# Constant matmuls in TensorE's waits, from the last attention units to the first expert tile

## What was changed

Matmuls of ones ahead of some of TensorE's waits.

`keep_warm(n)` issues `n` bf16 matmuls of a constant array of ones, 128 x 512 each, into `psQ`. Nobody reads the result. It is called ahead of the first window sum of units 12 to 15 (14 matmuls each), ahead of the logits of unit 14 (8), ahead of the transposes of unit 15 (12), ahead of its count (12), and once more (10) when the semaphores of all the scatters have arrived, before `stage4_pe`. Each call stands ahead of the wait of its stage.

```diff
--- before.py
+++ after.py
@@ -1409,6 +1409,8 @@
             pe.wait_ge(s_const, 16)
             pe.wait_ge(s_zero, 8)
 
+            APART = 8
+
             def turn_first(w, k):
                 if isinstance(w, int) and w == 0:
                     turn(w)
@@ -1456,8 +1458,17 @@
                 if not is_ahead(w):
                     qkv(w, k)
 
+            def keep_warm(n):
+                pe.wait_ge(s_qs, NU + 3)
+                for _ in range(n):
+                    nc.tensor.matmul(psQ[:, :], onesb[:, :],
+                                     onesb[:, :].rearrange("p (o m) -> p o m", o=1).to_broadcast([P, 4, P]),
+                                     start=True, stop=True)
+
             def window_sum(c):
                 def stage(u, k):
+                    if c == 0 and isinstance(u, int) and u > NU - APART + 3:
+                        keep_warm(14)
                     if c == 0:
                         need(pe, s_aT, u)
                     pe.wait_ge(s_wv, C * u + c + 1)
@@ -1485,6 +1496,8 @@
                 mm.then_inc(s_wo, 1)
 
             def turn_x2(u, k):
+                if isinstance(u, int) and u == NU - 1:
+                    keep_warm(12)
                 pe.wait_ge(s_xn2, u + 1)
                 need(pe, s_lgs, u)
                 pe.wait_ge(s_xT, min(u + APART + 1, NU) if isinstance(u, int) else u + APART + 1)
@@ -1494,6 +1507,8 @@
                 mm.then_inc(s_x2p, 1)
 
             def logits(u, k):
+                if isinstance(u, int) and u == NU - 2:
+                    keep_warm(8)
                 pe.wait_ge(s_x2T, u + 1)
                 for c in range(C):
                     for i in range(KC):
@@ -1525,11 +1542,13 @@
                     nc.tensor.matmul(psQd[:, 0:WH], ones1[:, :], crow[:, 1, :], start=True,
                                      stop=True).then_inc(s_cnp, 1)
 
-            APART = 8
             run_steps(pe, NU, [(0, turn_first), (1, qkv_ahead), (1, turn_then), (7, window_sum(0)), (9, turn_x2),
                                (7, window_sum(1)), (9, logits), (10, count_pairs), (7, out_product),
                                (1, qkv_then), (2, connect)], 2, NU)
 
+            for n in range(2):
+                pe.wait_ge(s_scat[n], 16 * TOPK * NT // 2)
+            keep_warm(10)
             stage4_pe(pe)
```

## The program it belongs to

```python
x = x + layernorm(attn(layernorm(x), wq, wk, wv, wo, bo, ...))   # 4 x 1024 rows of 256
x = x + layernorm(ffn(layernorm(x), gate, W1, b1, W2, b2))

# attn: 16 heads of 16, a window of 7 keys around each row
scores = einsum('bhld,bhlwd->bhlw', Q, Kw) / sqrt(16)
fw = softmax(scores) * conn              # conn: one weight for each head and window place
fw = fw / (fw.sum(-1) + 1e-9)
out = einsum('bhlw,bhlwd->bhld', fw, Vw)
return out @ wo.T + bo

# ffn: softmax gate over 8 experts, the two best, renormalised
h = relu(einsum('btd,edh->beth', x, W1) + b1)      # 256 -> 512
expert_out = einsum('beth,ehd->betd', h, W2) + b2  # 512 -> 256
out = einsum('bte,betd->btd', gate_topk, expert_out)
```

## Baseline

| | us |
|---|---|
| median of 3 runs | 643.99 |
| the profiled execution's own time | 643.43 |
| its span in the profile | 641.6 |
| PE busy | 520.7 (81%) |
| DVE busy | 466.3 (73%) |
| ACT busy | 331.4 (52%) |
| POOL busy | 344.5 (54%) |

### Its profile

The page is one execution under the profiler, slowest core; times in us unless marked ns, Lnnn a source line. Parts: engine busy times, 40 slices in busy tenths (PEclk is TensorE's granted clock), DMA queues, the critical chain, the costliest instruction groups (busy, mean ns, idle before and its releaser), DMA issues.

```text
span 641.6 us, 13500 instructions
## 1 busy us (share of the span) xinstructions
PE 520.7 (81%) x3792; PEld 488.0 (76%) x3793; DVE 466.3 (73%) x1055; ACT 331.4 (52%) x637; POOL 344.5 (54%) x370
## 2 busy tenths in 40 slices
PE   8999899999999677778305999999999999996000
PEld 3779699999998667777204999999999999996000
DVE  6488997989898989782383776676676676773593
ACT  1652444444544332322213867677677777772493
POOL 2114674688888888787770133434334344344194
PEclk9999999999999888877555999999999999999555
DMA  9436111121222122212293223223232232321893
GB/s 319 68 66 167 34 35 34 34 67 67 67 67 67 66 67 67 66 67 67 75 234 120 68 68 100 84 81 97 69 97 81 83 98 66 98 65 61 322 339 133
DMA packets 38907, 63.02 MB, mean 98 GB/s; under 512 B 9389, under 2 KB 27696, under 8 KB 38224
## 3 DMA queue, kind: packets, MB, share of 16 engines
q1 hardware_dynamic: 30240, 42.23, 22.2%
q0 software_dynamic: 6816, 18.69, 8.7%
q10 hardware_dynamic: 1808, 1.58, 1.1%
HBM read 34.12 MB, written 26.83 MB: 95 GB/s over the span
## 4 chain that ended last, share of the span: by engine, by line
PE 55%; POOL 17%; issue 9%; DVE 3%; DMA 3%; ACT 1%; SPq 0%; DVEq 0%; POOLq 0%; ACTq 0%
PE psC L1466 10%; POOL wval L711 7%; PE psC L686 6%; PE psC L691 6%; PE psC L687 6%; POOL rows_in L849 5%; PE psA L668 3%; PE psA L669 3%; PE psA L670 3%; PE psB L670 3%; PE psB L668 3%; PE psB L669 3%; PE psT L637 3%; PE psA L1437 2%; PE psT L1500 1%
## 5 line engine op out<-in xcount | busy, mean ns | idle before, releaser
L596 POOL DMA_INDIRECT rows_back<-ysb,K x78 | 92.9, 1191 | 164.6 <-DVE K L540 148.1
L1466 PE MATMUL psC<-con,wval 128*128 128x128 f32 x896 | 117.5, 294 | 23.9 <-POOL wval L711 23.9
L1466 PEld LDWEIGHTS psC<-con,wval 128*128 128x128 f32 x896 | 114.3, 210 | 26.5 <-issue 26.3
L711 POOL TENSOR_TENSOR wval<-fw,V 128x1792 f32<-128x1792 f32 x32 | 103.1, 3244 | 16.7 <-DVE fw L1035 13.3
L849 POOL DMA_INDIRECT rows_in<-Q,slots x64 | 66.8, 1043 | 24.9 <-issue 24.6
L686 PE MATMUL psC<-w2l,hTh 128*128 x312 | 77.3, 281 | 0.9 <-issue 0.9
L687 PE MATMUL psC<-w2h,hTh 128*128 x312 | 77.1, 280 | 0.0
L521 DVE TENSOR_TENSOR w1l<-w1r,w1h 128x1024 fp32r<-128x1024 f32 x39 | 47.8, 1225 | 30.7 <-issue 29.8
L983 DVE TENSOR_TENSOR prod<-psB,K 128x1792 f32<-128x1792 f32 x32 | 64.3, 2014 | 1.9 <-ACT psB L1318 0.9
L995 DVE TENSOR_REDUCE raw<-prod 128x112 f32<-128x1792 f32 x32 | 63.2, 1999 | 0.0
L686 PEld LDWEIGHTS psC<-w2l,hTh 128*128 128x128 f32 x312 | 58.8, 188 | 1.1 <-issue 1.1
(11 more groups left out here) (209 smaller groups left out, 1256.6 us busy)
## 6 DMA issues: line engine op xcount, KB each, us to landing
xg<-rows_in SPq DMA_DIRECT2D x39, 258.0 KB, 2.8
yp<-rows_back SPq DMA_DIRECT2D x16, 512.0 KB, 5.1
xs<-in_x SPq DMA_DIRECT2D x4, 1024.0 KB, 11.2
w1r<-in_w SPq DMA_DIRECT2D x8, 512.0 KB, 3.6
w2r<-in_w SPq DMA_DIRECT2D x8, 512.0 KB
out_x<-fin SPq DMA_DIRECT2D x8, 512.0 KB, 3.3
rows_in<-fill SPq DMA_DIRECT2D x11, 258.0 KB, 5.0
rows_back<-ysb,K POOLq DMA_INDIRECT x78, 2.7
```

The source lines that it names most:

```text
L596: nc.gpsimd.indirect_dma_start(rows_back, bass.IndirectOffsetOnAxis(ap=xid[:, k, b:b + 1], axis=0), ysb[:, k, b, :], None).then_inc(s_yst[ ...
L711: return on.tensor_tensor(wval[:, c, lo * D:hi * D].rearrange("p (a d) -> p a d", d=DH), fw[:, c, lo * H:hi * H].rearrange("p (a o) -> p a ...
L1466: mm = nc.tensor.matmul(psW[:, (i * C + c) * P:(i * C + c + 1) * P], wval[:, c, w * D + i * P:w * D + (i + 1) * P], ident, start=(w == 0), ...
```

## On the chip

Run time went down by 1.0%.

The kernel with the constant matmuls takes 637.31 us (median; 635.31 to 638.53) against 643.68 us before in the same comparison, a ratio of 0.9900 with a 95% interval of 0.9878 to 0.9922, 6.4 us less. The profiled execution took 638.53 us, its span is 636.7 us.

What follows compares the result with a forecast made beforehand. TensorE was taken to lack clock, not work, in the last four attention units. Attention 3.6 + 2.4 = 6.0 us plus 1.0 us at the first tile made 7.0 us; 6.0 taken off 643.99 left 638.0 us, range 635.2 to 642.2.

Steps and rivals of the forecast that it cites:

- TensorE lacked clock, not time: Last four attention units: TensorE waits for GpSimd's weighted values at clock 0.50; first window sum 6.01 us, second 3.29 us.
- each first sum should lose about 2.7 us: Last four attention units: 14 matmuls, 2.8 us, fit the 3.65 us wait and keep the clock high.
- the discount: Attention: GpSimd's in-order scatters hold back part of the next softmax, so the first three units get 1.2 us each.
- GpSimd's idle 2.68 us before the row statistics: Last attention unit: nearly all of this idle time should go, credited with 2.4 us.
- a later wait that might swallow it: After the summed gains of 7.0 us: a later wait may swallow one, so 6.0 us were taken off.
- The drain: After the last unit: GpSimd issues scatters back to back, so the fills there matter little.
- The first tile: Before the first expert tile: transposes perhaps 0.7 us later, hidden products 1.9 us less at full clock, net 1.0 us.
- The way in which it could have turned out slower: Attention and first tile: fills at 0.4 us each overrun waits, delaying four sums and the tile; 648 us, slower 0.08.

## Review

### Why the prediction was right, and which of its steps missed

The kernel was forecast at 638.0 us (635.2 to 642.2) and took 637.31 us, against 643.68 us for the kernel before in the same comparison. The main cause of the gain is TensorE's clock in the last four attention units, where constant matmuls (fills) in its waits kept the clock up for the first of a unit's two window sums. With the fills ahead of these first sums alone, the kernel took 638.51 us against 644.11 us, 5.6 us less, where the whole change gave 6.4 us; with all fills but these it took 641.27 us, 2.8 us less.

**What bounds attention there.** The forecast said that TensorE lacked clock, not time: it idled while GpSimd made the weighted values, the clock fell to 0.50, and the first sum took about 6 us where the second took 3.3 us. That was so. What counts is how long TensorE stands idle ahead of the sum, and not that there are matmuls in the wait: with 3 fills instead of 14, which left 3.00 to 4.18 us of idle time behind them, the sums took 4.99 to 6.30 us in the profiled execution, and the kernel took 641.68 us in the median, close to the 641.27 us without these fills. The Trainium skill ("TensorE: Matmul & The Clock Gate", section "HAM oscillation — how this bites in real kernels") describes this pattern, groups of matmuls with waits between them that each start at half rate. The trace of the kernel before agrees: behind waits of 3.65 to 4.82 us the four first sums took 5.40 to 6.27 us, the second ones 3.29 us.

**The step that failed: "each first sum should lose about 2.7 us".** Only two of the four did. The sums of units 12 to 15 took 5.40, 6.01, 5.89 and 6.27 us before and 4.99, 3.36, 4.84 and 3.36 us after: savings of 0.41, 2.65, 1.05 and 2.91 us, 7.0 us instead of 10.8 us. The forecast took the 3.65 us of idle time before unit 13 for all of them. Units 12 and 14 wait longer (4.82 and 4.72 us before), and behind 14 fills, which took 3.19 us and not the 2.8 us of the forecast, 2.00 and 2.78 us were left, after which the clock fell once more. With 22 and 25 fills ahead of these two units all four sums took 3.36 us.

**Why the sum held all the same.** The forecast let only a part of the saved time through, 6.0 us, since GpSimd's in-order work would hold the softmax back. The traces show 5.4 us between the output products of units 11 and 15 (67.06 us before, 61.68 us after), of 7.0 us saved in the sums. What passes is what GpSimd can take: it forms the weighted values as soon as VectorE's softmax weights (`fw`) are there, and TensorE's time counts only as far as GpSimd stands idle for them. Rows between 236 and 300 us, first before, then after (busy us, mean ns of one | idle time before them, releaser):

```profile
L711 POOL TENSOR_TENSOR wval<-fw,V 128x1792 f32<-128x1792 f32 x8 | 25.7, 3234 | 4.1 <-DVE fw L1035 4.1
L1015 DVE TENSOR_REDUCE zs<-ew 128x64 f32<-128x448 f32 x3 | 2.7, 914 | 0.0
```

```profile
L711 POOL TENSOR_TENSOR wval<-fw,V 128x1792 f32<-128x1792 f32 x8 | 25.8, 3246 | 1.2 <-DVE fw L1035 1.1
L1015 DVE TENSOR_REDUCE zs<-ew 128x64 f32<-128x448 f32 x4 | 3.7, 915 | 1.0 <-POOL ew L833 1.0
```

GpSimd's idle time ahead of the values falls from 4.1 to 1.2 us, and 0.84 us of what is left stand ahead of unit 12's values, where the fills cannot act yet. In turn a wait of VectorE for the weighted exponentials of GpSimd (`ew`) has appeared, 1.0 us: in GpSimd's order three scatters stand ahead of them. At unit 12's turn these are issued at 248.03, 249.39 and 250.66, and the multiplication of the exponentials starts at 251.64.

That GpSimd is the limit from there on shows in the starts of its values for units 12, 13 and 14, pieces of the chain that ended last (start us, us, what). With the whole change:

```profile
239.77 4.69 POOL wval L711 x2
255.21 4.62 POOL wval L711 x2
271.00 4.62 POOL wval L711 x2
```

With 22 and 25 fills ahead of units 12 and 14, and all four first sums at 3.36 us:

```profile
237.69 4.69 POOL wval L711 x2
253.14 4.19 POOL wval L711 x2
268.93 4.62 POOL wval L711 x2
```

From unit to unit that is 15.44 and 15.79 us in the one and 15.45 and 15.79 us in the other, against 15.77 and 17.34 us before the change (starts at 237.44, 253.21 and 270.55 us). The kernel with the longer fills saved another 3.1 us in its sums, and its attention was only 0.2 us shorter (61.49 us): the two sums that stayed slow in the whole change cost next to nothing. That GpSimd is the limit is read from these traces; no kernel with less work on GpSimd was run.

So the reason for the discount was right, but its size, 1.2 us a unit, came from no row, and that it lies so near is in part luck. The split was rougher than the total: 1.2 us for each of units 12 to 14 and 2.4 us for unit 15. The intervals between the output products shortened by 0.21, 2.56 and -0.03 us for units 12 to 14 (16.94, 16.27 and 17.33 us before; 16.73, 13.71 and 17.36 us after) and by 2.64 us for unit 15 (16.52 to 13.88 us), where GpSimd's idle 2.68 us before the row statistics shrank to 0.23 us, as forecast. The forecast also took 1.0 us off its sum of 7.0 us for a later wait that might swallow it. By the marks the parts come to 6.7 us (5.4 in attention, 0.1 in the drain, 1.2 in the experts) and by the measured times to 6.4 us, so no later wait took a whole microsecond.

**The drain.** The forecast gave its fills nothing, as GpSimd issues scatters back to back there. That was right within what can be measured. The places of the last rows in the lists are ready 19.28 us after the start of the last output product instead of 20.26 us, but the scatters are a queue of GpSimd by then, and they land 39.53 us after that mark instead of 39.61 us. With the drain's and the first tile's fills the kernel took 641.27 us, with those of the first tile alone 641.83 us, and the intervals overlap.

**The first tile.** Forecast: 0.7 us lost to the fills, which are in the way of the first transposes, and 1.9 us won in the hidden products at full clock, net 1.0 us with rounding down. The gain is as forecast: from the first hidden product to the last expert matmuls it takes 239.2 us with the whole change, 1.9 us less than the 241.1 us before, and 239.2 to 239.4 us in all five kernels with these ten fills. The loss is not fixed. With the whole change the first hidden product started 6.96 us after the scatters had landed, 0.6 us later than the 6.36 us before, so the net was 1.3 us; with the ten fills alone it started after 6.11 us, earlier than before, as the clock had risen under the fills and the first transposes ran at full clock too (0.60 us for four, where they took 1.09 us). The ten fills alone made the kernel 2.3 us faster (1.1 to 2.7 us).

**The way in which it could have turned out slower** was that the fills run at half clock, overrun the waits and put the sums off. In attention they did not, for they follow the unit before at once: 14 took 3.19 us each time, not 5.6 us. Before the first tile, after over 20 us of idle time, ten took 4.42 us in the whole change and 3.63 to 4.42 us in the other kernels, and cost at most 0.6 us.

### What to carry to other kernels

Where TensorE waits in every round of a pipeline and its clock falls with it, read the duration of the first group of matmuls after the wait against that of the next one: the difference is what constant matmuls can give back, and they were free here as long as they started right behind the last real work and ended before the operand came. Size them by the wait of each round and not by one of them, since rests of 2.00 and 2.78 us were enough to lose the clock; then ask which engine the chain runs through once the time is saved, as the gain ends there (here after 5.4 to 5.6 us of attention, whether the sums had saved 7.0 or 10.1 us); the idle time of that engine before the change is a first measure of what there is to win (here 4.1 us ahead of GpSimd's values and 2.7 us before its last row statistics, of which 5.4 us came). A fill that starts after a long rest runs at half clock itself at first (ten took 3.63 to 4.42 us) and may be in the way of the first real work; here it paid, since TensorE is busy almost without a break in the tiles that follow, and so keeps the time.

### What the runs showed of the hardware

The idle time after which the clock falls is not one number. Behind the fills ahead of unit 12, 2.00 us of idle time let it fall in the kernel with the whole change (4.99 us for the sum), while 2.23 us ahead of unit 13 left it up in the kernel with 22 and 25 fills ahead of units 12 and 14 (3.36 us for the sum), in this row:

```profile
256.54 3.36 PE L1477 MATMUL psC<-con,wval 128*128 128x128 f32 x28 [2.23 <-POOL wval L711]
```

The Trainium skill ("TensorE: Matmul & The Clock Gate", section "What's actually happening") says that the monitor behind the gate runs freely and does not start anew with the kernel, so that the point at which the clock rises depends on where in its window the first matmul falls. The two cases above are of the clock's fall and would fit the same picture; no run here varied the phase by itself, so this is not shown.

One execution can differ from another by 2 us or more before any of this begins. In the profiled execution of the whole change TensorE waited 2.60 us for the first normalised rows, and 0.89 us in that of the kernel before; the projections after it ran at half clock (3.78 us for a group that took 1.99 us), and unit 11's first window sum started 2.6 us later (226.80 against 224.22 us) though no instruction of the program differs up to there. That is why the experiments are compared from mark to mark within each trace, and by medians of several runs.
